# Moving the context, the output projection and the residual of each attention window by one slot

### What is the reference?

```python
# attention, windows of 128 rows, 16 heads of 16
scores = jnp.einsum('bwhqd,bwhkd->bwhqk', q, k) * scale + rel_bias[rel]
probs = jax.nn.softmax(scores, axis=-1)
ctx = jnp.einsum('bwhqk,bwhkd->bwhqd', probs, v)
x = _layernorm(x + ctx @ Wd + bd)
# state space layer: 16 states (n) for each of 512 channels, scanned over 512 rows
dA = jnp.exp(d_t[..., None] * A)
state = state * dA + (d_t * u_t)[..., None] * B_t[:, None, :]
y_t = jnp.einsum('ben,bn->be', state, C_t)
# gated by silu(x), then residual, layer norm and the feed-forward layer
```

### What does the change do?

The context of a window (VectorE), its transposes (TensorE) and their copy (ScalarE), the output projection and the residual each move to the next slot. On TensorE the output projection is issued ahead of scores, transposes and values of its slot. A state whose transposes would fall just ahead of the residual in `bank_turn` has them two slots later, and its gather follows one slot behind. `add_state` is issued after the scores of its slot; the two share slots 14, 26 and 38. On VectorE the row maximum comes ahead of the residual. The slot of the norm stays.

```diff
--- before.py
+++ after.py
@@ -106,25 +106,28 @@
 
 
 def out_slot(w):
-    return window_slot(w) + 4
+    return window_slot(w) + 5
 
 
 def residual_slot(w):
-    return window_slot(w) + 6
+    return window_slot(w) + 7
+
+
+def state_slot(n):
+
+    at = EC * (n + 1)
+    return at + (2 if at + 1 in [residual_slot(w) for w in range(TT)] else 0)
 
 
 def gather_slot(n):
-
-    at = EC * (n + 1)
-    return at + (2 if at in [residual_slot(w) for w in range(TT)] else 1)
+    return state_slot(n) + 1
 
 
 def turn_uses():
 
     uses = []
     for s in range(SLOTS):
-        if s and s % EC == 0:
-            uses.append(("state", s // EC - 1))
+        uses += [("state", n) for n in range(DS) if state_slot(n) == s]
         uses += [("out", w) for w in range(TT) if out_slot(w) == s]
     return uses
 
@@ -612,9 +615,9 @@
                     if max_slot(a) + 1 == s:
                         probs_out(a)
                 for w in range(TT):
-                    if window_slot(w) + 3 == s:
+                    if window_slot(w) + 4 == s:
                         context_out(w)
-                    if min(residual_slot(w) + 4, CHUNKS - DA_BANKS - 1) == s:
+                    if min(residual_slot(w) + 3, CHUNKS - DA_BANKS - 1) == s:
                         norm1(w)
                 if FIRST_SIGN <= s and (s - FIRST_SIGN) % SIGN_EVERY == 0:
                     next_signs(1)
@@ -892,17 +895,17 @@
             for s in range(SLOTS):
                 if EC <= s < CHUNKS:
                     scan(s)
+                for a in range(UNITS):
+                    if max_slot(a) == s:
+                        row_max(a)
                 for w in range(TT):
                     if residual_slot(w) == s:
                         residual1(w)
-                for a in range(UNITS):
-                    if max_slot(a) == s:
-                        row_max(a)
                 for n in range(DS):
                     if gather_slot(n) == s:
                         gather(n)
                 for w in range(TT):
-                    if window_slot(w) + 2 == s:
+                    if window_slot(w) + 3 == s:
                         context(w)
             gate()
             for i in range(OT):
@@ -1179,23 +1182,25 @@
             add_zeros(WARM_FIRST)
             for s in range(SLOTS):
                 n, at = divmod(s, EC)
-                if n and at == 0:
-                    state_T(n - 1)
-                if n and at == 2:
-                    add_state(n - 1)
+                for m in range(DS):
+                    if state_slot(m) == s:
+                        state_T(m)
+                for w in range(TT):
+                    if out_slot(w) == s:
+                        attention_out(w)
                 for a in range(UNITS):
                     if a % 2 == 0 and max(max_slot(a) - SCORES_AHEAD, 0) == s:
                         scores(a)
+                if n and at == 2:
+                    add_state(n - 1)
                 for a in range(UNITS):
                     if max_slot(a) + 1 == s:
                         probs_T(a)
                     if value_slot(a) == s:
                         values(a)
                 for w in range(TT):
-                    if window_slot(w) + 3 == s:
+                    if window_slot(w) + 4 == s:
                         context_T(w)
-                    if out_slot(w) == s:
-                        attention_out(w)
                 if s == CHUNKS - 2:
                     for i in GATE_ORDER:
                         gate(i)
```

### What does the profiler show before the change?

How to read it: one execution, slowest core, us unless ns; L and a number is a source line. 1 busy time by engine, 2 the same in 40 slices (tenths; PEclk the granted TensorE clock), 3 DMA queues, 4 the chain that set the end, 5 groups by cost and what they waited for, 6 DMA issues and landing times.

```text
span 209.4 us, 3244 instructions; the slowest of 8 cores (204.7 to 209.4 us)
## 1 busy us (share of the span) xinstructions
PE 188.3 (90%) x1187; PEld 141.1 (67%) x1187; DVE 158.2 (76%) x222; ACT 131.5 (63%) x257; POOL 99.5 (47%) x70
## 2 busy tenths in 40 slices
PE   7699999899989998999899999998849998999970
PEld 7242443359789885888678885887439997767620
DVE  0079089497899886997969986999996984784654
ACT  2054694468798968499838977498559911843300
POOL 1013000008989986689577986599982020000001
PEclk9889975999999999999999999999985999999997
DMA  5997049970101111622510711529705000000002
GB/s 154 241 329 286 10 69 319 366 300 2 64 26 40 63 66 40 223 47 71 211 64 5 258 69 46 220 25 311 327 3 200 0 3 0 0 2 0 3 0 100
DMA packets 6017, 23.89 MB, mean 114 GB/s; under 512 B 833, under 2 KB 1233, under 8 KB 4210
## 3 DMA queue, kind: packets, MB, share of 16 engines
q1 hardware_dynamic: 5538, 22.51, 32.2%
q10 hardware_dynamic: 464, 1.18, 2.1%
HBM read 23.12 MB, written 0.57 MB: 113 GB/s over the span
## 4 chain that ended last, share of the span: by engine, by line
PE 70%; DVE 12%; ACT 8%; issue 5%; DMA 3%; POOL 1%; POOLq 0%; ACTq 0%; DVEq 0%
PE bank L1140 8%; PE bank L1114 7%; DVE h L707 6%; PE bank L1126 6%; ACT probs L511 6%; PE bank L936 5%; PE bank L1078 5%; PE bank L932 4%; PE bank L1063 4%; PE bank L1011 4%; PE bank L1034 3%; DMA ctx_delta<-inT_dram 3%; PE bank L1135 3%; PE bank L1007 3%; PE bank L1020 3%
## 5 line engine op out<-in xcount | busy, mean ns | idle before, releaser
L375 POOL TENSOR_TENSOR b_x<-u,bc_row 128x1024 f32<-128x1024 f32 x30 | 71.4, 2395 | 30.4 <-DVE u L685 30.4
L707 DVE TENSOR_TENSOR_SCAN h<-bank,b_x 128x512 f32<-128x512 f32 x64 | 74.6, 1204 | 4.0 <-ACT bank L503 3.8
L503 ACT ACTIVATE bank<-ctx_delta,a_neg 128x512 f32<-128x512 f32 x64 | 43.4, 696 | 19.4 <-DVE h L707 19.1
L1140 PE MATMUL bank<-ones 128*128 128x128 f32 x214 | 31.7, 295 | 4.5 <-DVE acc L718 2.5
L1140 PEld LDWEIGHTS bank<-ones 128*128 128x128 f32 x214 | 28.2, 206 | 6.1 <-DVE acc L718 2.9
L399 POOL TENSOR_TENSOR h<-h,bc_row 128x512 f32<-128x512 f32 x16 | 20.3, 1270 | 16.5 <-DVE h L707 16.5
L511 ACT ACTIVATE probs<-bank,neg_max 128x128 f32<-128x128 f32 x64 | 18.2, 370 | 2.8 <-DVE neg_max L724 2.8
L1135 PE MATMUL bank<-ones,zeros 128*128 128x128 f32 x120 | 19.5, 281 | 0.0
L1135 PEld LDWEIGHTS bank<-ones,zeros 128*128 128x128 f32 x120 | 16.3, 191 | 3.8 <-issue 3.8
L1078 PE MATMUL bank<-ident,h 128*128 128x128 f32 x128 | 18.6, 290 | 0.2 <-POOL h L399 0.2
L394 POOL TENSOR_TENSOR rs<-ve,neg_half 128x1 f32<-128x1 f32 x2 | 1.3, 672 | 33.7 <-DVE ve L868 33.7
(11 more groups left out here) (129 smaller groups left out, 297.4 us busy)
## 6 DMA issues: line engine op xcount, KB each, us to landing
w_raw<-w_dram SPq DMA_DIRECT2D x6, 1024.0 KB, 8.2
bc_row<-bc_scratch SPq DMA_DIRECT2D x16, 320.0 KB, 4.7
d_a<-w_dram SPq DMA_DIRECT2D x4, 1024.0 KB, 11.2
xT_k<-xT_dram SPq DMA_DIRECT2D x1, 1024.0 KB, 12.6
x<-x_dram SPq DMA_DIRECT2D x1, 1024.0 KB, 15.5
xT_k<-w_dram SPq DMA_DIRECT2D x1, 1024.0 KB, 10.1
ctx_delta<-w_dram SPq DMA_DIRECT2D x1, 1024.0 KB, 4.6
wqkv<-wqkv_dram SPq DMA_DIRECT2D x1, 768.0 KB, 13.8
```

The source lines that it names most:

```text
L375: nc.gpsimd.tensor_tensor(b_x[:, n % 2, halves(i)], u[:, halves(i)], b_row[:, n % BROWS].unsqueeze(1).to_broadcast([P, EH, S]), ALU.mult)\
L503: nc.scalar.activation(bank_da[k % DA_BANKS][:], delta[:, c], ACT.Exp, scale=a_neg[:, c, n:n + 1])\
L707: nc.vector.tensor_tensor_scan(h[:, n % 2, c], bank_da[k % DA_BANKS][:], b_x[:, n % 2, c], 0.0, ALU.mult, ALU.add)\
L1140: mm(to[:, 0:P], ones[:], ones[:], start=True, stop=True)
```

### How long did it take before?

| | before |
|---|---|
| median of 3 runs | 211.91 us |
| the profiled execution's own time | 211.52 us |
| its span on the slowest core | 209.4 us |
| TensorE matmul (PE) busy | 188.3 us (90%) |
| VectorE (DVE) busy | 158.2 us (76%) |
| ScalarE (ACT) busy | 131.5 us (63%) |
| GpSimd (POOL) busy | 99.5 us (47%) |
| the chain that ended last | PE 70%, DVE 12%, ACT 8%, issue 5% |

### What was predicted before the run?

It took TensorE to bound the kernel from 60 to 130 us, then VectorE's scans. A cost of 1.4 us less gains of 1.1 and 0.4 us gave -0.1 us: 211.8 us, 8 times in 10 between 210.3 and 213.4 us.

### Did it help?

Change in run time: +1.2%.

The changed kernel took 214.96 us (median of 5 runs, 214.24 to 231.77) against 211.91 us before (by then 5 runs, 211.78 to 213.28); the ratio is 1.012, with a 95% interval of 1.0079 to 1.0161, so about 2.5 us slower (1.012 x 211.91 = 214.4). The ratio leaves disturbed executions out, the medians do not. The prediction was 211.8 us, with 213.4 us as its upper end.

What follows compares the result with a forecast made beforehand.

Steps and rivals of the forecast that it cites:

- The mechanism of the new stall: Slots 14, 26, 38: added states, scan, maximum, exponential take about 3.1 us against TensorE's 2.6 us; first transposes stall some 0.6 us.
- The size of a window: Later transposes and the context's transposes together cost about 0.45 us for each of three windows, 1.4 us in all.
- The 0.3 us: On TensorE, behind the new and the later stall, the next transposes of the probabilities come 0.3 us later.
- The old stall: TensorE's transposes of the probabilities wait for ScalarE, 0.80 us in each window before; said to stay about as long.
- The context's 0.2 us: The context's transposes on TensorE, before hidden in the stall, cost 0.2 us behind it.
- In the first three windows this is off the path, as TensorE rules: A scan of 1.15 us fills VectorE's 1.84 us idle ahead of each residual; no gain in the first three windows.
- The end: About 1.1 us gained at 130 us, where VectorE takes over, and about 0.4 us in the tail.
- The rival: ScalarE's context copy lands 0.5 us late for the output projection in each window: 213.3 us; slower by over 0.3%: chance 0.32.

### Why was the prediction wrong?

The forecast was 211.8 us, no difference to speak of; measured were 214.96 us, 1.2% slower (0.8% to 1.6%).

**The main cause: the added states (the finished state's other half, added up by TensorE) issued behind the scores instead of ahead of them.** The scan that opens a state waits for them (2.62 us idle ahead of it), and the row maximum, the decay and the exponentials queue behind that scan on VectorE and ScalarE. Three runs show it. The changed kernel with this one order put back took 209.88 us, 1.2% faster than before. The kernel before with this one order changed took 214.41 us, as slow as the whole change. And with TensorE's order left as changed, but maximum and exponentials ahead of scan and decay, a window fell from 24.08 to 23.20 us, 0.88 of the 1.25 us that putting the order back gives. That kernel's total, 214.38 us, did not follow: in its profile the clock fell at the first pair of units on six of eight cores, for 1.3 us, and at eight output projections; what its total is made of is not shown. By the steps of the schedule the order costs 1.20 + 2.55 = 3.75 us on top of the rest of the change, which gains 2.55 us.

- *The mechanism of the new stall: right.* It named the scan, the maximum and the exponentials as the chain and put the stall at 0.6 us; the trace has 0.75 us, in the place named. The chain took 3.36 us, not 3.1 us, against 2.61 us of other work (2.6 us forecast).
- *The size of a window: the step that failed.* It said that the next transposes of the probabilities on TensorE come 0.3 us later, that the context's transposes add 0.2 us, and so 0.45 us for each of three windows, 1.4 us in all. Measured are 0.83 us up to output projection 0 and 0.66 us in each of the two windows behind it, 2.15 us in all. The second transposes of a pair of units come 11.10 us behind the last ones of the pair before, against 10.48 us: 0.62 us, twice the forecast. The 0.3 us did not follow from its own terms: a new stall of 0.6 us ahead of an old one that "stays about as long" moves what follows by 0.6 us. The old stall did stay about as long, 0.66 us against 0.80 us, and 0.75 - 0.14 us is the 0.6 us measured. (The two terms also add up to 0.5 us a window, not 0.45.) The context's 0.2 us was right (0.22 us); in the second and third window a stall one pair later fell from 0.52 to 0.39 us and took part of it back.
- *"In the first three windows this is off the path, as TensorE rules": wrong for the moves taken together.* This was said of the hole of VectorE ahead of the residual, and nothing else was put down as a gain there. With the added states put back, the moved slots take 0.59 us off each window (22.83 against 23.42 us). TensorE was busy 90% of the span, but its stall of 0.80 us sat on a chain through VectorE and ScalarE. Before, the context stood between the row maximum and the next scan; moved, it no longer does, the decay behind that scan starts 2.26 us behind the maximum in place of 3.11 us, and the stall falls to 0.38 us. That is read from the trace; which move gave how much was not run alone with the added states in their old place. The forecast took the stall as fixed, so it saw neither the gain nor that the added states spend more than all of it: a window goes from 22.83 to 24.08 us, 1.25 us each.
- *The end: over-sized.* It forecast a gain of 1.1 us where VectorE takes over and of 0.4 us in the tail. From output projection 2 to the transposes of the quantised rows it is 45.06 us against 46.01 us: 0.95 us. The last output projection has moved a slot too, and its context and copy now hold it up, by 1.01 and 0.46 us, where 0.49 and 0.44 us were lost before.
- *The rival was not what happened.* It had the context's copy on ScalarE come 0.5 us late for the output projection in each window. The copy did not come late for the output projections of the first three windows: they run on from the bias row without a wait. It did come late once, for the last, by 0.46 us.
- *Not foreseen: the clock.* The schedule gives 2.15 - 0.95 = 1.2 us where the forecast had -0.1 us; by the schedule alone the kernel would have taken 213.1 us, an estimate from these steps, inside the forecast's range of 210.3 to 213.4 us. On some cores output projections ran at a granted clock of about 0.55 and took 3.4 to 3.8 us in place of 1.98 us. In two profiles of the change the slowest core with one spans 1.5 us more than the slowest core without. 1.2 + 1.5 = 2.7 us, near the 2.5 us of the ratio. The 1.5 us is no fixed price: core 5 lost 3.1 us at two of them and had been 1.7 us ahead, so it matters which core is hit. That the change brings them on is likely, not shown: there were 4 and 6 of 32 in its two profiles, one before (on the fastest core), one with the added states put back, none with the context put back, none with the added states alone moved. Filling the two stalls of a window with more filler matmuls gave 213.15 us, within the noise of the change's 214.53 us beside it, and left four at the last window. What brings them on stays open.

### What carries over to other kernels?

Before moving work behind other work on the busiest engine, ask who waits for it on the other engines and what is queued there behind that wait; here 1 us of transposes, issued behind the scores, held a scan for 2.6 us, and the scan held a softmax that did not need it. A change that bundles several moves is worth taking apart even when it loses: here all but one of the moves made the kernel 1.2% faster, and that one spent more than all of it. In the kernel with the maximum first the window shrank and the total did not: a step's gain has to be found again in the total before it counts. A stall in the profile is not a fixed cost: follow its chain back before calling a gain on another engine off the path.

### What did the runs show of the hardware?

The same program on the same chip granted TensorE its full clock on some cores and about half of it on others, at the same instructions and behind the same stalls: in the change, core 0 and core 5 both wait 1.01 and 0.46 us ahead of the last output projection, which takes 1.98 us on core 0 and 3.39 us on core 5. The Trainium skill, in "TensorE: Matmul & The Clock Gate", section "What's actually happening", says that how many matmuls run before the clock rises at a kernel's start differs between runs of one kernel; the two profiles of the change show the like for its fall at the output projections: cores 4 and 5 in one, cores 0, 3, 5, 6 and 7 in the other. Such a loss is to be read per core, as the slowest core sets the time.
